# Sixteen query tiles of a sparse attention loop, taken by turns from two batches

**Profiler page.** The page is one execution under the profiler, slowest core; times in us unless marked ns, Lnnn a source line. Parts: engine busy times, 40 slices in busy tenths (PEclk is TensorE's granted clock), DMA queues, the critical chain, the costliest instruction groups (busy, mean ns, idle before and its releaser), DMA issues. The chain is left out here.

```text
span 1354.8 us, 27164 instructions
## 1 busy us (share of the span) xinstructions
PE 1233.3 (91%) x8975; PEld 1009.9 (75%) x8975; DVE 1077.1 (80%) x2119; ACT 632.0 (47%) x1389; POOL 498.1 (37%) x902
## 2 busy tenths in 40 slices
PE   4899999997747999989999999999995799999997
PEld 3688888886535887779887777788874688888886
DVE  5799999997578888986548788996314699999997
ACT  3455555554915444433344444433333455555554
POOL 3133333330017544445336545455422133333331
PEclk9999999998758888988888889988876799999999
DMA  1577777772122011110011111101000377676774
GB/s 50 121 148 151 150 152 150 149 152 51 52 73 70 10 38 39 39 32 9 23 39 40 38 39 39 33 9 38 8 2 16 84 148 147 147 147 147 151 147 95
DMA packets 90585, 107.42 MB, mean 79 GB/s; under 512 B 58048, under 2 KB 73600, under 8 KB 82304
## 3 DMA queue, kind: packets, MB, share of 16 engines
q1 hardware_dynamic: 90496, 106.23, 34.9%
HBM read 101.59 MB, written 4.60 MB: 78 GB/s over the span
## 5 line engine op out<-in xcount | busy, mean ns | idle before, releaser
L260 ACT ACTIVATE silu_f<-bank 128x512 f32<-128x512 f32 x264 | 158.2, 599 | 245.8 <-PE bank L401 245.8
L399 PE MATMUL bank<-xhi_f,whi_f 128*128 128x512 f32 x528 | 211.3, 400 | 1.5 <-issue 1.5
L401 PE MATMUL bank<-xhi_f,wlo_f 128*128 128x512 f32 x528 | 210.7, 399 | 0.0
L348 DVE TENSOR_TENSOR act_f<-gated_f,mask_f 128x512 f32<-128x512 f32 x256 | 184.5, 721 | 32.5 <-DMA mask_f<-mask_dram_f 15.4
L400 PE MATMUL bank<-xlo_f,whi_f 128*128 128x512 f32 x528 | 209.6, 397 | 0.0
L353 DVE TENSOR_TENSOR alo_f<-act_f,ahi_f 128x512 fp32r<-128x512 f32 x264 | 203.8, 772 | 0.4
L192 POOL CAST whi_f<-raw_f 128x256 fp32r<-128x256 f32 (+1 forms) x132 | 61.2, 464 | 370.7 <-issue 263.8
L269 ACT ACTIVATE ahi_f<-act_f 128x512 fp32r<-128x512 f32 x264 | 165.3, 626 | 22.0 <-DVE act_f L348 18.2
L338 DVE TENSOR_TENSOR gated_f<-silu_f,bank 128x512 f32<-128x512 f32 x256 | 173.6, 678 | 2.2 <-PE bank L401 1.6
L1025 PE MATMUL bank<-ctab,hot 128*128 128x128 f16 x2048 | 147.1, 239 | 11.4 <-DVE G L935 8.4
L1025 PEld LDWEIGHTS bank<-ctab,hot 128*128 128x128 f16 x2048 | 135.9, 109 | 20.2 <-DVE G L935 9.0
(11 more groups left out here) (194 smaller groups left out, 2266.2 us busy)
## 6 DMA issues: line engine op xcount, KB each, us to landing
mask_f<-mask_dram_f SPq DMA_DIRECT2D x128, 512.0 KB, 6.2
idxb<-idx_dram SPq DMA_DIRECT2D x60, 256.0 KB, 3.6
raw_f<-n_ffn_expert_gate_k_dram SPq DMA_DIRECT2D x64, 64.0 KB, 5.8
raw_f<-in_ffn_expert_up_k_dram SPq DMA_DIRECT2D x64, 64.0 KB, 5.5
raw_f<-n_ffn_expert_down_k_dram SPq DMA_DIRECT2D x64, 64.0 KB, 5.1
muq_dram<-qsp SPq DMA_DIRECT2D x4, 512.0 KB, 3.5
muq<-muq_dram SPq DMA_DIRECT2D x16, 128.0 KB, 2.1
cwin<-cpad SPq DMA_DIRECT2D x80, 16.0 KB, 1.8
```

Source lines behind the costliest of these rows:

```text
L260: act_e.activation(silu[m % 2][:, :], gate_ps[m % 2][:, :], ACT.Silu).then_inc(silu_done, 1)
L348: dve.tensor_tensor(act[m % 2][:, :], gated[m % 2][:, :], mask[slot][:, c * CHUNK:(c + 1) * CHUNK], ALU.mult).then_inc(masked_done, 1)
L399: pe.matmul(out, whi[slot][:, i, :], hi, start=first, stop=False)
L401: return pe.matmul(out, wlo[slot][:, i, :], hi, start=False, stop=last)
```

**Starting point.**

- time, median of 3 (lowest to highest): 1360.41 us (1357.0 to 1363.29)
- profiled execution, its own time: 1356.56 us
- its span: 1354.8 us
- busy over the whole span: PE 91%, PEld 75%, DVE 80%, ACT 47%, POOL 37%
- attention loop in the span: from about 372 to 1032 us
- PE busy from 439 to 983 us, sixteen stretches of 34 us: 521.6 of 544 us
- the last 50 us of the loop, 983 to 1033 us: PE busy 44.19, DVE 7.53
- VectorE's first index scores, first one-hot columns, first output: 378.2, 390.5, 451.3 us

**Reference program.**

```python
x = x + 0.5 * ffn(layernorm(x))          # x: 2 batches x 1024 tokens x 128
x = x + attn(layernorm(x))
x = x + 0.5 * ffn(layernorm(x))

# attn, cut to what the loop does (8 heads, 4 index heads, K_TS 96, LW 64)
c_kv = x @ W_dkv                                                   # 32 wide
I = einsum('bths,h->bts', relu(einsum('bthd,bsd->bths', q_i, k_i)), idx_w)
local = (kpos >= qpos - LW + 1) & (kpos <= qpos)
I = where(local, inf, I); I = where(kpos > qpos, -inf, I)
_, idx = top_k(I, 96)                     # 64 local keys and 32 far ones per query
key_c, value = (c_kv @ W_uk)[idx], (c_kv @ W_uv)[idx]
scores = (q_c . key_c + pope(q_r) . pope((x @ W_kr)[idx])) * scale
out = (softmax(scores) . value) @ W_out
```

**Patch.**

`place(i)` gives batch 0 with k = i/2 for even i, and batch 1 with k = 7 - (i-1)/2 for odd i. The order of (batch, k) is now (0,0), (1,7), (0,1), (1,6), (0,2), (1,5), (0,3), (1,4), (0,4), (1,3), (0,5), (1,2), (0,6), (1,1), (0,7), (1,0). Everything that took batch or place from `i // TILES` or `i % TILES` now asks `place`, and everything that addressed tokens by i asks `token_tile`. The engines' programs and their order inside a step are otherwise the same.

```diff
 def place(i):
-    return i // TILES, i % TILES
+    return (0, i // 2) if i % 2 == 0 else (1, TILES - 1 - i // 2)
+
+def token_tile(i):
+    b, k = place(i)
+    return TILES * b + k

 def width(i):
-    k = i % TILES
+    k = place(i)[1]
     return 128 if k == 0 else 128 * k + 64

 def chunks(n):
-    return range(4) if n % TILES else range(LOCAL // 32, 4)
+    return range(4) if place(n)[1] else range(LOCAL // 32, 4)

 def key_tiles(n, p):
-    return range(n % TILES + (p >= 2))
+    return range(place(n)[1] + (p >= 2))
...
         def far_pairs(i):
-            return range(PAIRS_B) if i % TILES else range(LOCAL // (2 * BLK), PAIRS_B)
+            return range(PAIRS_B) if place(i)[1] else range(LOCAL // (2 * BLK), PAIRS_B)
...
                         if b:
-                            sp.wait_ge(a_emptied, A_AT[("ctx", n - TILES, PAIRS_B - 1)] + 1)
+                            sp.wait_ge(a_emptied, A_AT[("ctx", 0, PAIRS_B - 1)] + 1)
...
-                                 muq_dram[n, :, :]
+                                 muq_dram[token_tile(n), :, :]
...
-                rotate(dst, muq[n % 2], TILES * k + n % TILES, HEADS).then_inc(q_rotated, 1)
+                rotate(dst, muq[n % 2], TILES * k + place(n)[1], HEADS).then_inc(q_rotated, 1)
...
-                dve.tensor_tensor(x_out[:, i, :], x[:, i, :], o[:, 0:D], ALU.add).then_inc(v_emptied, 1)
+                dve.tensor_tensor(x_out[:, token_tile(i), :], x[:, token_tile(i), :], o[:, 0:D], ALU.add).then_inc(v_emptied, 1)
...
-                tokens = xnT[:, 128 * i:128 * i + 128]
+                tokens = xnT[:, 128 * token_tile(i):128 * token_tile(i) + 128]
...
-                pe.matmul(o[0:CQ, 0:128], wdq[:, :], xnT[:, 128 * n:128 * n + 128],
+                pe.matmul(o[0:CQ, 0:128], wdq[:, :], xnT[:, 128 * token_tile(n):128 * token_tile(n) + 128],
...
-                    if i % TILES == 0:
-                        pe.wait_ge(head_loaded, 16 * (i // TILES + 1))
+                    if place(i)[1] == 0:
+                        pe.wait_ge(head_loaded, 16 * (place(i)[0] + 1))
```

More of the change, by code:

```diff
@@ L865, in add_scores @@
                 w = width(i)
-                link(dve.tensor_tensor(I[:, w - 128:w], I[:, w - 128:w], (late if i % TILES else early)[:, :], ALU.add))
+                link(dve.tensor_tensor(I[:, w - 128:w], I[:, w - 128:w], (late if place(i)[1] else early)[:, :], ALU.add))
             def pick(i, r, part):
```

**Effect.** New time over old: 1.0071, so slower.

| | before | after |
|---|---|---|
| time, median of 6 (lowest to highest) | 1360.16 us (1357.0 to 1363.5) | 1370.05 us (1368.95 to 1371.62) |
| ratio, 95% interval | | 1.0071 (1.0052 to 1.0089) |
| profiled span | 1354.8 us | 1367.5 us |
| loop: first index-query matmul to last output | 375.4 to 1031.7, 656.3 us | 379.4 to 1044.4, 665.0 us |
| fill: to the first score matmul of tile 0 | 36.9 us | 59.9 us |

The kernel became 0.7% slower, 9.9 us by the medians. The loop of the profiled execution is 8.7 us longer; another 4.0 us of its longer span lie ahead of the loop, where the code is the same. The fill costs 23.0 us more and the rest gives 14.3 us back. All boundaries are start times of single instructions: the fill ends at the first score matmul of tile 0, and each later stretch ends at an addition of an output tile (`out` on VectorE), so the stretches of the loop add up to it.

The account below looks back on a forecast made before the run. TensorE was taken to set the loop's pace, VectorE leading only in the fill. Plus 20 us for the fill, 10 taken back in the steady part, 5 returned to waiting: plus 15, less a little for clock, 1373 us (1357 to 1390).

Parts of the forecast that it names:

- The fill: Ahead of tile 0: 25 us more VectorE work, some 5 falling into its idle time, so plus 20 us.
- one-hot columns: In the fill: 24 more one-hot instructions add 15 us, or 12 us if they run faster with GpSimd quiet.
- the searches: In the fill: eleven search passes at about 1.15 us against eleven at 0.49 add 7 us.
- the score additions: In the fill: some nine more score additions of 0.5 to 0.8 us add 6 us.
- The steady part: After the fill: mixed loads relieve heavy steps, taking back 10 of TensorE's 22 us idle; 5 go back to waiting.
- 5 us in the other direction: Light-gather steps: one-hot columns for k = 7 or 6 need VectorE some 37 us, TensorE 32; 5 us back to waiting.
- an unearned gain of 10 us: Steady part: 10 of TensorE's 22 us of idle time taken back by mixed loads.
- The end: Short steps at the end: bound by the chain of waits between the engines, so nothing gained or lost there.
- The clock: Whole sum: a little less than plus 15 us, as the clock rises where TensorE pauses (0.95 against 0.90).

**Why the prediction was right, and where its steps missed.**

The forecast was 1373 us, slower by about 0.9%; the kernel took 1370.05, 0.7% slower.

**The main cause.** By turns, the tile with the most keys comes second, so its index scores, its search and its one-hot columns all stand in the fill of the pipeline, where VectorE leads and TensorE has little else to do. VectorE was busy 54.4 us there instead of 29.8, the fill took 59.9 us instead of 36.9, and TensorE was idle for 34.0 us of it instead of 17.9. Three runs isolate it. With the first four tiles put back to k = 0, 1, 2, 3 and the alternation kept, the ratio to the kernel before was 0.9997 (0.9979 to 1.0014). With the order of before and 24 extra VectorE instructions in the fill alone, the fill grew by 10.8 us and the kernel took 1.0071 times as long (1.0045 to 1.0096); that this equals the ratio of the change is chance. In a step in the middle, where VectorE was busy only 16.5 of 40.2 us, the same 24 left the kernel at 0.9996 (0.9974 to 1.0018).

**The fill (forecast: 25 us more VectorE work, 5 of it hidden, plus 20).** Right in kind and near in size. VectorE's busy time grew by 24.6 us and the fill by 23.0, so only 1.6 us were hidden. Of the pieces, one-hot columns took 12.6 us (forecast 12 to 15), the searches 7.3 (7), the score additions 5.3 (6).

**The steady part (forecast: 10 us of TensorE's idle time back, since heavy steps are relieved).** This step failed. No order that alternates shows it: after step 0 TensorE was idle for 30.3 us with the change and 30.5 with the light fill and alternation, against 25.7 before and 25.4 to 25.6 where the middle was sorted. The reason given for 5 us in the other direction was the true one: in the step with one-hot columns of k = 6 beside a gather of k = 1, 44.1 us long, VectorE was busy 35.95 us and TensorE idle for 5.9; the step after it left TensorE idle for 0.5. The longest wait of TensorE in that step of 44.1 us goes back to VectorE by way of ScalarE (what waited, for what: us in total, times, longest):

```profile
PE bank L987 <- ACT relu L759: 3.9, 1, 3.9
ACT relu L759 <- DVE score L864: 3.9, 1, 3.9
```

TensorE's index scores stood for ScalarE to empty a bank, and ScalarE for VectorE, which adds up scores only behind the one-hot columns of the step.

**What was left out of the sum.** The fill was charged at its length. But TensorE had done 6.8 us more of its own work in it (25.88 against 19.05), which the rest no longer had to do, and step 0, with the heavy gather now in it, left TensorE idle for 1.5 us instead of 6.1. The sum in TensorE's time is: idle in the fill plus 16.2, step 0 minus 4.5, later steps plus 4.6, busy time minus 7.6 (606.7 to 599.1), together 8.7 us, the loop's own lengthening. So the forecast's total was close by luck: an unearned gain of 10 us stood in for credits it had not seen.

**The end (forecast: nothing).** The last two steps took 49.2 us instead of 66.1. By idle time that is work moved and no gain: with batch 0 upwards and batch 1 downwards, a light end and no heavy fill, TensorE's idle time in the loop was 49.6 us, as before. But in that run the last step took 25.3 us at a granted clock of 0.50, where with the change the same matmuls took 19.0 us at 0.86, so it does not show that a light end is worth nothing at the higher clock.

**The clock (forecast: a little of the 15 us back).** Right in sign. In both kernels the granted clock is mixed from stretches at the lower level (1.2 GHz, 0.50) and at the upper one; after the fill it was 0.88 against 0.87. An estimate from the traces, in stretches of 1 us: TensorE's busy time multiplied by the granted clock comes to 516.8 us in the loop before and 513.9 with the change, so what the lower level costs fell from some 90 to some 85 us. That is 4 to 5 us of the 7.6 by which the busy time fell. That TensorE's pauses raised the clock, as the forecast had it, is not shown.

**What stays open.** TensorE's busy time fell by 7.6 us with the change, and by 2 to 5 us in the four other orders. The gather's matmuls, which ran at a mixed clock, account for 3.9 (147.1 to 143.2 us). Behind the share of the clock some 3 us are left, and no run shows their cause. The Trainium skill ("Perfetto Trace Analysis", section "Identifying the Most-Contended Engine") holds matmul busy time to be a poor measure of a kernel's distance from the peak, because matmuls are pipelined. The trace agrees so far that busy time is not the amount of work: with the order of tiles untouched and 24 VectorE instructions added in the fill, busy time came out at 609.2 us, 2.5 above that of the kernel before, while its product with the clock stayed at 516.8. The gain of the upwards-then-downwards order, 0.9974 (0.9957 to 0.999), is of the same kind: busy time 3.7 us less, the product 516.6.

**What to carry to other kernels.**

In a software pipeline ask of every reordering which work stands ahead of the first full step: there the stages have nobody to hide behind, and 24 VectorE instructions that cost nothing measurable in a middle step in which VectorE had idle time cost 0.7% of the whole kernel. Put the cheapest items first, until every stage has work. No order here gained by balanced steps. By the waits seen, balancing can pay only if the engine that leads has idle time in the heavy ones that a lighter neighbour can take away; count the result in idle time of that engine and not in the lengths of stretches, since a stretch that grows may have taken over its work.

**What the hardware showed beyond this.**

- The last tile was k = 0 of batch 1 both with the change and in the upwards-then-downwards order, with the same 144 matmuls in the last step. It took 19.0 us at a granted clock of 0.86 in the one, and 25.3 us at 0.50, which is the lower level of 1.2 GHz, in the other. In the step ahead TensorE had been busy 27.5 of 30.2 us in the first and 25.2 of 28.1 in the second, so nothing in the two rows foretells which end gets the full clock. The fills had 0.50 to 0.59 in all kernels: TensorE runs there at the lower level most of the time.
- With the change the same one-hot instruction on 128x1024 elements took between 466 and 850 ns. In the part of the fill in which they stand, 400 to 439.3 us, with GpSimd busy 13.0 of 39.3 us, the median was 592 ns; in the step from 479.0 to 523.1 us, with GpSimd busy 20.7 of 44.1, it was 672. The Trainium skill ("SBUF — State Buffer", section "SBUF: two separate sides") says that VectorE in a two-port mode and GpSimd take one pair of SBUF ports in turns, each for a whole instruction. The trace fits that; no run here took GpSimd away to show it, or shows in which mode the instruction ran.
